# Filler matmuls, the place of a bias spread and small work between engines in a hypergraph convolution on eight cores

## What was changed

TensorE runs nine filler pairs at the start instead of five, and one filler behind the first sums goes. The bias row is read into partition 0 of a tile with 128 rows that VectorE has cleared, by a load on ScalarE's queue instead of SyncE's, and the matmul that spreads it takes all 128 rows; for b1 it stands behind the first sums instead of ahead of them. The additions of epsilon ahead of both layer norms' powers, and the shift of the second one, move from VectorE to GpSimd, the shift in two instructions instead of one. The queues of all four computing engines are put in a new order; every other call is the same.

```diff
-    WARM_UPS = 5
+    WARM_UPS = 9
-        b_row = sb("b_row", [1, DH + D])
+        b_rows = sb("b_rows", [P, DH + D])
+        minus_mean_o = sb("minus_mean_o", [P, N, B])
@@ sync
-            sp.dma_start(b_row[:], b1_b2.partition_broadcast(1)).then_inc(b_loaded, 16)
@@ gpsimd
             def hidden_rstd(n):
+                for b in range(B):
+                    pool.wait_ge(mvh_made[b], n + 1)
+                pool.tensor_scalar(var_h[:, n], mv_h[:, n, :, 1], EPS, None, ALU.add).then_inc(varh_made, 1)
                 pool.wait_ge(varh_made, n + 1)
                 pool.tensor_tensor(rstd_h[:, n], var_h[:, n], minus_half[:], ALU.pow).then_inc(rstdh_made, 1)
             def out_rstd(n):
+                pool.wait_ge(mvo_made, B * (n + 1))
+                pool.tensor_scalar(var_o[:, n], mv_o[:, n, :, 1], EPS * HALF * HALF, None, ALU.add).then_inc(varo_made, 1)
                 pool.wait_ge(varo_made, n + 1)
+            def out_shift(n):
+                pool.tensor_scalar(minus_mean_o[:, n], mv_o[:, n, :, 0], -1.0, None, ALU.mult).then_inc(minus_mean_made, 1)
+                pool.wait_ge(minus_mean_made, n + 1)
+                pool.wait_ge(rstdo_made, n + 1)
+                pool.tensor_tensor(shift_o[:, n], minus_mean_o[:, n], rstd_o[:, n], ALU.mult).then_inc(shift_made, 1)
             def last_out_rstd(b):
+                pool.wait_ge(mvo_made, tile(N - 1, b))
+                pool.tensor_scalar(var_o[:, N - 1, b:b + 1], mv_o[:, N - 1, b, 1:2], EPS * HALF * HALF, None,
+                                   ALU.add).then_inc(last_varo_made, 1)
...
@@ scalar
             act.dma_start(adj_in[:, 0, 1], adj_t[0, :, 1]).then_inc(first_adj_loaded[1], 16)
+            act.wait_ge(rows_cleared, 1)
+            act.dma_start(b_rows[0:1], b1_b2.partition_broadcast(1)).then_inc(b_loaded, 16)
...
             cut_s(0, 0)
+            cut_row0(1)
             cut_s(0, 1)
-            cut_row0(1)
-            keep_b1()
             scale_edges_hi(1, 0)
             scale_edges_hi(1, 1)
             cut_w1(0)
             cut_w1(1)
+            cut_x(1)
             cut_a(0)
+            keep_b1()
             cut_s(1)
-            cut_x(1)
...
@@ vector
-            def hidden_var(n): ...
-            def out_var(n): ...
-            def last_out_var(b): ...
-            def out_shift(n): ...
+            dve.memset(b_rows[:], 0.0).then_inc(rows_cleared, 1)
             make_h(0, 0)
             make_h(0, 1)
             invert_counts(0)
-            cut_factor_hi(0)
             scale_edges_hi(0, 0)
             scale_edges_hi(0, 1)
+            cut_factor_hi(0)
...
@@ tensor
             def spread_b1():
                 pe.wait_ge(b_loaded, 16)
-                pe.matmul(z_ps[:, 1], ones[0:1, :], b_row[:, 0:DH], start=True, stop=True).then_inc(b1_spread, 1)
+                pe.matmul(z_ps[:, 1], ones[:], b_rows[:, 0:DH], start=True, stop=True).then_inc(b1_spread, 1)
             def spread_b2():
-                pe.matmul(o_ps[:, 1], ones[0:1, :], b_row[:, DH:DH + D], start=True, stop=True).then_inc(b2_spread, 1)
+                pe.matmul(o_ps[:, 1], ones[:], b_rows[:, DH:DH + D], start=True, stop=True).then_inc(b2_spread, 1)
...
             stay_warm(WARM_UPS)
-            spread_b1()
             both_ways_hi(0, 0)
             both_ways_hi(0, 1)
             both_ways_lo(0, 0)
             both_ways_lo(0, 1)
-            stay_warm(1)
+            spread_b1()
             gather_x_hi(0, 0)
             stay_warm(2)
             gather_x_lo(0, 0)
             both_ways_hi(1, 0)
             gather_x_hi(0, 1)
+            both_ways_lo(1, 0)
+            gather_x_lo(0, 1)
             both_ways_hi(1, 1)
-            gather_x_lo(0, 1)
-            both_ways_lo(1, 0)
+            spread_b2()
             both_ways_lo(1, 1)
-            spread_b2()
...
```

More of the change, by code:

```diff
@@ L118, in hypergraph_kernel @@
         w2_loaded = sem("w2_loaded")
+        rows_cleared = sem("rows_cleared")
         b_loaded = sem("b_loaded")
@@ L182, in hypergraph_kernel @@
         rstdo_made = sem("rstdo_made")
+        minus_mean_made = sem("minus_mean_made")
         shift_made = sem("shift_made")
@@ L298, in _ @@
             cut_row0(3)
+            widen_beta(0)
             cut_x(3)
-            widen_beta(0)
+            widen_beta(1)
             make_skip(0)
-            widen_beta(1)
             hidden_rstd(0)
+            make_skip(1)
             cut_y(0, 0)
-            make_skip(1)
+            cut_y(0, 1)
             hidden_rstd(1)
-            cut_y(0, 1)
+            make_skip(2)
+            make_skip(3)
             cut_y(1, 0)
-            make_skip(2)
             cut_y(1, 1)
@@ L312, in _ @@
             out_rstd(0)
-            make_skip(3)
+            out_shift(0)
             hidden_rstd(3)
@@ L317, in _ @@
             cut_y(3, 0)
+            out_rstd(1)
             cut_y(3, 1)
-            out_rstd(1)
+            out_shift(1)
             out_rstd(2)
+            out_shift(2)
             last_out_rstd(0)
@@ L430, in _ @@
             cut_w1(1)
+            cut_x(1)
             cut_a(0)
+            keep_b1()
             cut_s(1)
-            cut_x(1)
             cut_row0(2)
             halve_b2()
+            cut_row0(3)
             scale_edges_hi(2, 0)
             scale_edges_hi(2, 1)
-            cut_row0(3)
             cut_x(2)
@@ L441, in _ @@
             scale_edges_hi(3, 0)
+            relu(0, 0)
+            cut_s(2)
+            scale_edges_hi(3, 1)
             cut_x(3)
-            cut_s(2)
-            cut_t(0, 0)
-            scale_edges_hi(3, 1)
+            relu(0, 1)
+            hidden_mean(0)
             centre_gain(0)
             centre_gain(1)
+            cut_a(2)
+            cut_t(0, 0)
             cut_g(0)
             cut_g(1)
-            cut_a(2)
+            cut_s(3)
             cut_t(0, 1)
-            cut_s(3)
-            relu(0, 0)
-            relu(0, 1)
             relu(1, 0)
-            hidden_mean(0)
             cut_t(1, 0)
@@ L459, in _ @@
             relu(1, 1)
-            hidden_mean(1)
-            hidden_squares(1)
+            cut_a(3)
             cut_y(0, 0)
@@ L464, in _ @@
             cut_y(0, 1)
-            cut_a(3)
+            hidden_mean(1)
+            hidden_squares(1)
             relu(2, 0)
@@ L469, in _ @@
             relu(2, 1)
+            cut_y(1, 1)
+            hidden_mean(2)
+            relu(3, 0)
             cut_t(2, 1)
-            hidden_mean(2)
-            cut_y(1, 1)
             hidden_squares(2)
-            relu(3, 0)
             cut_t(3, 0)
@@ L477, in _ @@
             hidden_mean(3)
-            cut_t(3, 1)
             hidden_squares(3)
             cut_y(2, 0)
+            normalise_out(0, 0)
             cut_y(2, 1)
-            normalise_out(0, 0)
+            cut_t(3, 1)
             cut_y(3, 0)
+            normalise_out(0, 1)
             cut_y(3, 1)
-            normalise_out(0, 1)
             normalise_out(1, 0)
@@ L568, in hidden_moments @@
                 dve.bn_aggr(mv_h[:, n, 0], bn_h[:, n]).then_inc(mvh_made[0], 1)
[L570 to L573, removed]
             def cut_t(n, b):
@@ L606, in out_moments @@
                 dve.bn_aggr(mv_o[:, n, b], bn_o[:, n, b]).then_inc(mvo_made, 1)
[L608 to L620, removed]
             def normalise_last_out(b):
@@ L666, in _ @@
             make_h(1, 1)
+            invert_counts(1)
             clamp_degrees(0)
-            invert_counts(1)
-            invert_degrees(0)
             cut_factor_hi(1)
             cut_s(0, 0)
+            invert_degrees(0)
             cut_s(0, 1)
+            node_scale(0)
             cut_factor_lo(1)
-            node_scale(0)
             scale_edges_lo(1, 0)
@@ L677, in _ @@
             cut_a(0)
-            cut_s(1)
             make_h(2, 0)
@@ L682, in _ @@
             invert_counts(2)
+            cut_s(1)
             cut_factor_hi(2)
+            make_h(3, 0)
             cut_factor_lo(2)
+            make_h(3, 1)
+            scale_edges_lo(2, 0)
             invert_degrees(1)
-            scale_edges_lo(2, 0)
             node_scale(1)
+            invert_counts(3)
             scale_edges_lo(2, 1)
+            cut_factor_hi(3)
             scale_z(0, 0)
-            make_h(3, 0)
-            make_h(3, 1)
             scale_z(0, 1)
-            invert_counts(3)
-            cut_factor_hi(3)
+            weigh_gain(0)
+            cut_factor_lo(3)
             cut_a(1)
-            weigh_gain(0)
+            cut_s(2)
             weigh_gain(1)
-            gain_means()
-            cut_s(2)
-            cut_factor_lo(3)
             clamp_degrees(2)
             scale_edges_lo(3, 0)
+            gain_means()
             invert_degrees(2)
-            cut_t(0, 0)
             node_scale(2)
@@ L707, in _ @@
             scale_z(1, 0)
+            weigh_beta(0)
+            scale_z(1, 1)
+            cut_t(0, 0)
             cut_g(0)
             cut_g(1)
-            weigh_beta(0)
+            cut_a(2)
```

(116 more changed lines are left out.)

## The program it belongs to

```python
def hypergraph_conv(x, adj, W, b):
    N, C, _ = adj.shape
    H = (adj != 0).astype(x.dtype)
    w = adj.reshape(N, -1)[:, :C]                 # the first row of adj
    xw = jnp.einsum('ncd,hd->nch', x, W)
    Dn = jnp.einsum('nce,ne->nc', H, w)
    Dn = jnp.where(Dn > 0, 1.0 / Dn, 0.0)
    Be = H.sum(axis=1)
    Be = jnp.where(Be > 0, 1.0 / Be, 0.0)
    m = Be[:, :, None] * jnp.einsum('nce,nch->neh', H, xw)
    return Dn[:, :, None] * jnp.einsum('nce,neh->nch', H, m) + b

h = relu(hypergraph_conv(x, adj, W1, b1))         # x: 32 x 256 x 256, W1: 512 x 256
h = layer_norm(h, gamma, beta)
y = hypergraph_conv(h, adj, W2, b2)               # W2: 256 x 512
out = _layernorm(x + (y + x), axis=-1)            # eps 1e-5
```

## Baseline

| | before |
|---|---|
| time, median of 2 runs | 62.82 us (62.69 to 62.95) |
| time of the profiled execution | 62.32 us |
| span of its slowest core | 60.2 us (all cores 58.9 to 60.2) |
| TensorE busy | 51.5 us (86%) |
| VectorE busy | 45.9 us (76%) |
| ScalarE busy | 34.3 us (57%) |
| GpSimd busy | 26.3 us (44%) |
| TensorE waits for the bias row | 1.2 us, once |
| granted TensorE clock, mean of the cores | 0.964 to 0.987 |

### Profiler output for the unedited kernel

The page is one execution under the profiler, slowest core; times in us unless marked ns, Lnnn a source line. Parts: engine busy times, 40 slices in busy tenths (PEclk is TensorE's granted clock), DMA queues, the critical chain, the costliest instruction groups (busy, mean ns, idle before and its releaser), DMA issues.

```text
span 60.2 us, 1112 instructions; the slowest of 8 cores (58.9 to 60.2 us)
## 1 busy us (share of the span) xinstructions
PE 51.5 (86%) x334; PEld 45.7 (76%) x334; DVE 45.9 (76%) x142; ACT 34.3 (57%) x79; POOL 26.3 (44%) x42
## 2 busy tenths in 40 slices
PE   3938999999999998999999999999999999971000
PEld 3913598968899877999899998998999999960000
DVE  0019938329996999999997999939989799799610
ACT  2614139766646938799992644308965945414800
POOL 4101001597454630009540795005924999385700
PEclk9999999999999999999999999999999999999985
DMA  0596979998600000000000000000000000022184
GB/s 0 154 146 205 298 215 327 367 273 278 176 1 0 5 0 0 11 5 0 0 0 0 0 0 0 11 0 0 0 0 0 0 0 11 0 90 84 73 297 152
DMA packets 2743, 4.79 MB, mean 80 GB/s; under 512 B 305, under 2 KB 817, under 8 KB 2738
## 3 DMA queue, kind: packets, MB, share of 16 engines
q1 hardware_dynamic: 2594, 4.59, 25.8%
q10 hardware_dynamic: 144, 0.13, 0.6%
HBM read 3.67 MB, written 1.05 MB: 78 GB/s over the span
## 4 chain that ended last, share of the span: by engine, by line
PE 62%; DVE 11%; POOL 8%; DMA 6%; ACT 3%; issue 3%; POOLq 1%; SPq 1%; DVEq 0%
PE z_ps L791 15%; PE y_ps L791 12%; PE a_ps L791 10%; PE s_ps L791 9%; DMA b_row<-b_b 6%; POOL y_lo L270 5%; DVE gain L631 4%; PE t_ps L885 4%; PE o_ps L791 3%; PE z_ps L801 3%; PE s_ps L885 1%; POOLq L29 1%; POOL rstd_h L266 1%; DVE t_lo L577 1%; POOL rstd_o L275 1%
## 5 line engine op out<-in xcount | busy, mean ns | idle before, releaser
L270 POOL TENSOR_TENSOR y_lo<-y_all,y_hi 128x256 fp32r<-128x256 f32 x8 | 5.8, 740 | 7.7 <-ACT y_hi L403 7.7
L403 ACT ACTIVATE y_hi<-y_all 128x256 fp32r<-128x256 f32 x8 | 3.3, 415 | 5.8 <-DVE y_all L588 5.8
L495 DVE TENSOR_SCALAR_CACHE_REDUCE HT<-adj_in 128x256 fp32r<-128x256 f32 x8 | 3.0, 413 | 4.3 <-DMA adj_in<-adj_t 4.3
L559 DVE SCALAR_TENSOR_TENSOR pre<-z_ps,dn,b_all 128x512 f32<-128x512 f32 x8 | 5.9, 742 | 0.2 <-PE z_ps L791 0.2
L242 POOL TENSOR_TENSOR x_lo<-x_in,x_hi 128x512 fp32r<-128x512 f32 x3 | 4.1, 1363 | 3.4 <-ACT x_hi L347 3.4
L256 POOL TENSOR_TENSOR skip<-x_in,b_all 128x512 f32<-128x512 f32 x4 | 5.2, 1297 | 0.0
L791 PE MATMUL z_ps<-w1t_hi,a_hi 128*128 128x512 f32 x16 | 5.1, 407 | 0.0
L791 PE MATMUL z_ps<-w1t_hi,a_lo 128*128 128x512 f32 x16 | 5.0, 405 | 0.0
L791 PE MATMUL z_ps<-w1t_lo,a_hi 128*128 128x512 f32 x16 | 5.0, 394 | 0.0
L797 PE MATMUL o_ps<-ones 128*128 128x128 f32 x16 | 3.9, 403 | 1.0 <-POOL ones L282 1.0
L547 DVE TENSOR_TENSOR a_lo<-a_ps,a_hi 128x512 fp32r<-128x512 f32 x4 | 2.7, 682 | 2.5 <-ACT a_hi L370 2.5
(11 more groups left out here) (120 smaller groups left out, 162.3 us busy)
## 6 DMA issues: line engine op xcount, KB each, us to landing
x_in<-x SPq DMA_DIRECT2D x4, 256.0 KB, 7.1
adj_in<-adj_t SPq DMA_DIRECT2D x3, 256.0 KB, 7.2
out<-res SPq DMA_DIRECT2D x3, 256.0 KB, 2.0
w1t_in<-w1t SPq DMA_DIRECT2D x2, 256.0 KB, 5.9
w_in<-w SPq DMA_DIRECT2D x1, 512.0 KB, 9.1
gamma_all<-gamma SPq DMA_DIRECT2D x1, 256.0 KB, 9.1
beta_all<-beta SPq DMA_DIRECT2D x1, 256.0 KB, 9.6
out<-res SPq DMA_DIRECT2D x2, 128.0 KB, 2.0
```

The costliest lines, as they stand in the source:

```text
L270: pool.tensor_tensor(y_lo[:, n, b], y_all[:, n % RING, b], read(y_hi[:, n, b]), ALU.subtract).then_inc(ylo_made, 1)
L403: act.activation(y_hi[:, n, b], y_all[:, n % RING, b], ACT.Copy).then_inc(yhi_made, 1)
L495: dve.tensor_scalar(HT[:, n, e], adj_in[:, n, e], 0.0, FEW, ALU.not_equal, ALU.add, accum_out=counts[:, n, e:e + 1]).then_inc(ht_made, 1)
L559: dve.scalar_tensor_tensor(out=pre[:, n % RING, b], in0=z_ps[:, b], scalar=dn[:, n, b:b + 1], in1=b1_all[:], op0=ALU.mult, op1=ALU.add).th ...
```

## A guess before measuring

TensorE, busy 51.5 of 60.2 us, was taken to bound the kernel. The start's 1.1 + 0.7 = 1.8 us, less 0.3 given back and nothing for GpSimd's addition, made a net 1.5 us: 61.3 us, range 60.4 to 62.7.

## Timing with the edit

The edit saved 4.4% of the run time.

| | before | after |
|---|---|---|
| time, median | 62.60 us (62.42 to 63.03, 10 runs) | 60.02 us (59.70 to 61.09, 11 runs) |
| ratio after to before | | 0.9555, 95% interval 0.9524 to 0.9586 |
| span of the slowest core | 60.2 us | 57.9 us |
| TensorE busy | 51.5 us | 50.5 us |
| VectorE busy | 45.9 us | 43.3 us |

The change is faster by 4.5%, 2.8 us of the 62.6 (2.6 to 3.0). Some executions of any kernel here run in a slower state; the medians hold all of them and differ by 2.6 us, the ratio and its interval hold the fast ones alone.

A forecast was written before the change was run, and what follows sets the result against it.

The forecast's parts named there:

- That TensorE bounds the kernel and only its stream counts: Whole kernel: TensorE is busy 51.5 of 60.2 us, so a change counts if it starts that stream earlier or shortens it.
- That the first 10 us ran at half speed, and that nine pairs would end this before the sums,: Kernel start: half speed until about 10.3 us; nine pairs fill the pause, sums end near 7.2 instead of 8.8 us.
- The start's size, 1.8 us by the prediction's sum,: First gather: starts near 8.3 instead of 9.36 us, its four matmuls take 0.5 instead of 1.19: 1.1 + 0.7 us.
- That the queues would on balance give back 0.3 us: VectorE, 20 to 25 us: busy 4.96 of 5 us, but loses ten small instructions and can start earlier; 0.3 us off.
- That the work moved to GpSimd would come out at nothing: Kernel end: GpSimd adding epsilon saves a 0.2 us handoff but pays about as much for its own addition: nothing.
- The strongest way to the other side: Start: no full speed before the sums, half-speed spread to 10.2 us, gather 0.8 us later, 63.7 us; slower by over 2%: 0.07.

The follow-up runs named there:

- the new start alone: Kernel before with nine fillers, bias spread on 128 rows behind the first sums, its load on ScalarE's queue, filler behind the sums gone: 61.17 us against 62.56.

## Review

### Why the time fell further than predicted

**The measured cause.** The change made the kernel faster by 2.8 us (ratio 0.9555 with an interval of 0.9524 to 0.9586; the medians are 62.60 and 60.02 us). Two causes stand behind it, and both bring TensorE's stream to an earlier end: on the slowest core its last matmul ended at 54.44 us before, at 53.06 with the new start alone and at 52.00 with everything. The first is that TensorE is at its full clock from 5.2 us on instead of 10.3 (medians of eight cores) until its last matmul. With the whole new start and nothing else the kernel before took 61.17 us, 1.2 us less (0.7 to 1.6). It takes both the additional pairs and the spread's change: the changed kernel took 61.96 us with five pairs, and 61.69 to 64.56 us with the spread on one row. The second is the new queue orders: with the new start and GpSimd's additional work but the old orders it took 61.67 us, 1.1 us less than before (ratio 0.9830), so the orders bring a further 1.7 us there. Some 0.7 us of that only wins back what GpSimd's work costs in the old orders, at the very end of the kernel.

**That TensorE bounds the kernel and only its stream counts** was right for this change: from its last matmul to the end of the span it is 5.8 to 6.0 us before and after. It isn't right for every order: with GpSimd's work in the old orders this stretch was 6.5 to 6.8 us.

**That the first 10 us ran at half speed, and that nine pairs would end this before the sums,** was right in substance. With five pairs in the changed kernel TensorE paused for 2.21 us ahead of the sums, the clock rose at 8.8 to 11.8 instead of 4.1 to 6.6 us, and the kernel took 61.96 us: taking the four pairs out costs 2.2 us of the 2.8, though only 1.0 us of it in the slowest core's span (59.1 against 58.1 us). The Trainium skill's page "TensorE: Matmul & The Clock Gate", section "What's actually happening", says that the default state is throttled and that activity releases the throttle; by that rule, the trace agrees, with a rise from 1.2 to 2.4 GHz during or behind the fillers. It isn't sure on every core: with the same start, and epsilon on VectorE, one core of eight rose only at 10.16 us.

**The start's size, 1.8 us by the prediction's sum,** was too large: alone it measured 1.2 us (0.7 to 1.6). The sum was 1.1 us for an earlier first gather and 0.7 us for four matmuls of it at full speed. The 1.1 came from the slowest core of the profile, where the bias row let the spread begin only at 4.70 us; on the other seven it began at 3.44 to 3.86 us. The median core began its first gather at 8.34 us before and at 7.50 with the new start alone, 0.8 us earlier. From there to the last matmul it then took 44.97 us instead of 45.33, a gain of 0.4 and not 0.7, because TensorE got 0.15 to 0.43 us more idle time, near 9 us, waiting for the low part of S or for the next graph's scaled edges.

**That the queues would on balance give back 0.3 us, because VectorE was full between 20 and 25 us,** is the step that failed, and it carries the time out of the range. The prediction gave the new orders no gain at all and took VectorE for a wall. With the new start alone VectorE was as full there (4.97 of 5 us), and TensorE idled 0.30 us in those 5 us, no more than the 0.29 before; the little that was given back was near 9 us. With the new orders VectorE was busy 4.41 us between 20 and 25 us, TensorE's idle time there was zero, and the waits near 9 us were 0.17 us at most. From the first gather to the last matmul the median core took 44.97 us with the new start alone and 43.89 us in the changed kernel. So in place of a loss of 0.3 us, the orders together with GpSimd's work gained 1.6 us on top of the start by the ratios (0.9813 to 0.9555), 1.2 us by the medians (61.17 to 60.02 us). The start's 1.2 and this 1.6 make the 2.8 us that were measured, where the prediction had 1.8 less 0.3.

**That the work moved to GpSimd would come out at nothing** holds for the old orders at best: there its time (61.67 us) was no better than without it (61.17 us), TensorE got a wait of 0.60 us for a low part that GpSimd made late, and VectorE waited 1.39 us for the last norm's power. In the new orders it counts. With the additions and the shift on VectorE, the first norm's additions put near their inputs, the kernel took 60.84 us, 0.8 us more than with them on GpSimd; with these additions behind later work in VectorE's queue it took 63.35 us, because GpSimd stood waiting for them for 9.1 us in all and TensorE then for 0.96 us at one place. The Trainium skill's page just named, section "Architectural detail: the array is 16× 32×32, not 1× 128×128", calls the queues of VectorE and ScalarE strictly first in, first out, and GpSimd's so for each of its cores. The trace agrees: on GpSimd no cut of y went ahead of a power that was still waiting; before one power it stood still for 2.51 us, and three cuts followed behind it. VectorE's queue lost twelve small instructions, not the ten that the prediction counted, which changes nothing in its sum.

**The strongest way to the other side** was a spread at half speed because full speed comes late. It is real, but needs another program. With nine pairs and the one-row spread left ahead of the sums the kernel took 63.89 us, 1.4 us more than before: on five of eight cores the spread took 2.07 us and the clock rose only at 13.0 to 13.5 us. With the spread behind the sums but on one row the clock had risen by 6.8 us on every core and fell back to half on four of eight, and the times went from 61.69 to 64.56 us. The prediction had named the one row as part of the slow start, but its sum gave the 128 rows no price.

**What stays open.** The new orders and GpSimd's work on the old start gained nothing in the time (62.62 against 62.56 us), though the slowest core's span was shorter (59.9 against 60.5 us, medians of all executions). The gain went into the time beyond that span, 2.2 to 3.4 us instead of 2.1, and with five pairs in the changed kernel it was as long (2.3 to 3.3 us). Neither the cause nor the place of this time is shown. The new orders shorten TensorE's stream behind the first gather by 1.1 us, and less idle time accounts for 0.6 of it; the rest isn't traced to anything. A spread on 128 rows ahead of the sums, with nine pairs, was not run, so it isn't shown that the spread has to move. The 128 rows were tested together with the load's queue and the clearing of the tile; that these have no part in the clock's fall is argued, not shown. No single queue's order was tried by itself.

### What to carry to other kernels

Fill TensorE's time ahead of the first data right up to that data, and look for small matmuls on a few rows in the first microseconds: with such a one the clock fell back to half on four cores of eight. Parts of such a change can be worth nothing or less by themselves (nine pairs alone cost 1.4 us, together with the spread's change they gained 1.2), so price the start as a whole, from all cores and not from the slowest one. Look at the spans as well as the times: a shorter span need not make a shorter time. And count a new queue order as work on the bound engine's waits: it is not neutral, and a small step for which another engine's queue stands still belongs where its inputs come, or on the waiting engine.

### What was not expected of the hardware

With a bias spread on one row, the granted clock fell from 1.00 to 0.50 on four of eight cores, 0.8 to 1.6 us behind the start of its two matmuls, with the sums on 128 rows just ahead of them. The four had risen first, at 4.53 to 5.27 us; the other four, which rose at 5.44 to 6.80 us, kept 1.00. With the spread on 128 rows no core of the changed kernel fell, not even the four that rose at 4.11 to 5.00 us. And where the first rise falls differs from core to core: with nine pairs ahead of a one-row spread it came between 4.60 and 5.65 us on three cores and between 13.0 and 13.5 us on five. The profile's clock column printed 1.00 for the time ahead of the first rise; only the durations tell (0.25 against 0.12 us for a matmul of 258 columns).
